# Two attention layers on one core: the last tile turned by TensorE, the value bias over 128 partitions, the last four blocks by halves

## What was changed

It has four parts.

- The last tile of each layer takes no trip through DRAM. ScalarE puts its adjacency rows in natural column order (`order_adj`), the exponentials are written in natural order, VectorE combines them in place, TensorE transposes the sixteen 128 by 128 squares into PSUM banks 0 to 3 (`turn_last`, ahead of the last quarter of mixing), and VectorE copies them out.
- The bias row of the values is a product of `ones` with a tile of 128 partitions, of which all but two are zero, instead of one over 2 partitions.
- The last group's last four blocks are mixed for the first half of the features and then for the second (`mix_last_blocks`); what follows is done by halves as well.
- At the start the product of the two biases stands behind the first queries (`fold_const`), there are seven more warming products, and some of VectorE's and ScalarE's steps change places.

```diff
+def by_copies(n):
+    return n % TILES != TILES - 1
...
-        bv_hl = sb("bv_hl", [2, LAYERS, D], F32R)
+        bv_hl = sb("bv_hl", [P, LAYERS, D], F32R)
...
# SyncE
             for n in range(ALL):
-                spread(n)
+                if by_copies(n):
+                    spread(n)
+                    sp.wait_ge(own_copied, COPIED[n] * BANDS)
+                else:
+                    sp.wait_ge(adj_ordered, n // TILES + 1)
                 if n + SLOTS < ALL:
-                    sp.wait_ge(own_copied, (n + 1) * BANDS)
                     load_adj(n + SLOTS)
...
# GpSimd
+            pool.memset(bv_hl[:].bitcast(F32), 0.0).then_inc(consts_made, 1)
...
# ScalarE
+                if n == TILES:
+                    act.wait_ge(last_turned, GROUP)
+                to, of = (probs_by_tile, scores) if by_copies(n) else (probs[:], psum[:, 0:CHUNKS].rearrange("p j n -> p (j n)"))
+                nc.scalar.activation(to, of, ACT.Exp, bias=exp_bias[:, n % 2:n % 2 + 1], scale=1.0,
...
+            def order_adj(n):
+                act.wait_ge(adj_loaded[n % SLOTS], BANDS * DMA * (n // SLOTS + 1))
+                act.wait_ge(tile_turned, (n - SLOTS + 1) * GROUP)
+                nc.scalar.activation(bands[:, n % SLOTS].rearrange("p b (t i c) -> p (b t) i c", t=GROUP, i=BANDS),
+                                     mix[:, n % SLOTS].rearrange("p (i t c) -> p t i c", i=BANDS, c=BAND),
+                                     ACT.Copy).then_inc(adj_ordered, 1)
...
             quarter(0, TILES - 1)
+            order_adj(TILES - 1)
             split_x1(0)
             softmax(TILES - 1)
-            copy_own(TILES - 1)
             quarter(0, TILES)
...
                 quarter(1, t)
+                if t == TILES - 1:
+                    order_adj(ALL - 1)
                 softmax(TILES + t)
-            copy_own(ALL - 1)
...
# VectorE
+                if not by_copies(n):
+                    dve.wait_ge(adj_ordered, n // TILES + 1)
+                    for c in range(CHUNKS):
+                        at = slice(c * BANK, (c + 1) * BANK)
+                        nc.vector.scalar_tensor_tensor(probs[:, at], probs[:, at], inv_sum[:, n % 2:n % 2 + 1],
+                                                       bands[:, n % SLOTS, c], ALU.mult, ALU.add).then_inc(combined, 1)
+                    return
...
+                if not by_copies(n):
+                    for q in range(GROUP):
+                        dve.wait_ge(last_turned, n // TILES * GROUP + q + 1)
+                        nc.vector.tensor_copy(piece(gg, k, q), psum[:, q, :]).then_inc(tile_turned, 1)
+                    return
...
+                    if gg == LAYERS * GROUPS - 1:
+                        dve.wait_ge(last_mixed, cc + 1)
...
             turn_tile(TILES - 2)
-            split_x1(1)
             keep_z(GROUPS - 2)
             turn_tile(TILES - 1)
+            split_x1(1)
             keep_q(GROUPS, first_pair)
...
# TensorE
-                            nc.tensor.matmul(bank_pair[:, k, 0:D], ones[0:2], bv_hl[:, layer], start=False, stop=False)
+                            nc.tensor.matmul(bank_pair[:, k, 0:D], ones[:], bv_hl[:, layer], start=False, stop=False)
...
+            def mix_last_blocks():
+                jj0 = LAYERS * GROUPS * BLOCKS - RING
+                for cc in range(CC):
+                    for jj in range(jj0, jj0 + RING):
+                        j = jj % BLOCKS
+                        for b in range(2):
+                            ...
+                            for a in range(2 - b):
+                                ins = nc.tensor.matmul(z_ps[:, cc, :], v_hl[:, a, j, cc * P:(cc + 1) * P],
+                                                       ring[:, jj % RING, b], start=False,
+                                                       stop=(j == BLOCKS - 1 and b == 1))
+                    ins.then_inc(last_mixed, 1)
+
+            def turn_last(n):
+                pe.wait_ge(exped, n + 1)
+                for q in range(GROUP):
+                    pe.wait_ge(combined, n * CHUNKS + q + 1)
+                    for part in range(QUARTER):
+                        j = q * QUARTER + part
+                        ins = nc.tensor.transpose(psum[:, q, part * P:(part + 1) * P], probs[:, j * P:(j + 1) * P], ident[:])
+                    ins.then_inc(last_turned, 1)
...
-            warm()
+            pe.wait_ge(consts_made, 1)
+            warm(WARM + 2)
             pe.wait_ge(ident_loaded, DMA)
             turn_weights(0)
+            warm(3)
             fold(0)
             fold_biases(0)
+            warm(2)
             queries(0, second_pair)
+            fold_const(0)
...
             j0 = BLOCKS * (GROUPS - 1)
+            turn_last(TILES - 1)
             for jj in range(j0 - QUARTER, j0):
                 mix_block(jj)
...
             j0 = BLOCKS * (LAYERS * GROUPS - 1)
+            turn_last(ALL - 1)
             for jj in range(j0 - QUARTER, j0):
                 mix_block(jj)
...
-            for jj in range(j0, j0 + BLOCKS):
+            for jj in range(j0, j0 + BLOCKS - RING):
                 mix_block(jj)
-            pe.wait_ge(z_kept, 2 * LAYERS * GROUPS)
+            mix_last_blocks()
             pe.wait_ge(y_added, 2 * (GROUPS - 1))
-            turn_rows(GROUPS - 1)
+            g = GROUPS - 1
+            for cc in range(CC):
+                pe.wait_ge(z_kept, 2 * (LAYERS * GROUPS - 1) + cc + 1)
+                for k in range(GROUP):
+                    ins = nc.tensor.transpose(first_pair[:, k // 2, k % 2 * D + cc * P:k % 2 * D + (cc + 1) * P],
+                                              x1T[:, cc, g * BANK + k * P:g * BANK + (k + 1) * P], ident[:])
+                    if cc == CC - 1 and k % 2 == 1:
+                        ins.then_inc(y_turned, 1)
```

More of the change, by code:

```diff
@@ L54 @@
 LO_BY_DVE = [sum(by_dve(k) for k in range(jj + 1)) for jj in range(LAYERS * GROUPS * BLOCKS)]
+def by_copies(n):
+    return n % TILES != TILES - 1
+COPIED = [sum(by_copies(k) for k in range(n + 1)) for n in range(ALL)]
+COPIED_OF_SLOT = [sum(by_copies(k) for k in range(n % SLOTS, n + 1, SLOTS)) for n in range(ALL)]
 LO_BY_POOL = [jj + 1 - LO_BY_DVE[jj] for jj in range(LAYERS * GROUPS * BLOCKS)]
@@ L151, in two_layer_attention @@
         x_loaded = [sem(f"x_loaded{i}") for i in range(CHUNKS)]
+        adj_ordered = sem("adj_ordered")
         adj_loaded = [sem(f"adj_loaded{i}") for i in range(SLOTS)]
@@ L160, in two_layer_attention @@
         w_turned, nat_hi, nat_lo = sem("w_turned"), sem("nat_hi"), sem("nat_lo")
-        folded, bias_folded = sem("folded"), sem("bias_folded")
+        folded, bias_folded, const_folded = sem("folded"), sem("bias_folded"), sem("const_folded")
         m_hi, m_lo, q_bias_made, row_const_made = (sem(n) for n in
@@ L172, in two_layer_attention @@
         exped, inverted, combined = sem("exped"), sem("inverted"), sem("combined")
-        tile_turned, mix_hi, mixed = sem("tile_turned"), sem("mix_hi"), sem("mixed")
-        pool_lo, dve_lo = sem("pool_lo"), sem("dve_lo")
+        tile_turned, last_turned, mix_hi, mixed = sem("tile_turned"), sem("last_turned"), sem("mix_hi"), sem("mixed")
+        pool_lo, dve_lo, last_mixed = sem("pool_lo"), sem("dve_lo"), sem("last_mixed")
         z_kept, y_turned, y_added = sem("z_kept"), sem("y_turned"), sem("y_added")
@@ L222, in spread @@
                 for i in range(CHUNKS):
-                    sp.wait_ge(bounced[i], len(others(i)) * DMA * (n + 1))
+                    sp.wait_ge(bounced[i], len(others(i)) * DMA * COPIED[n])
                     for at in others(i):
@@ L272, in _ @@
                     replace_rows(1)
-                    sp.wait_ge(own_copied, (ALL - 1) * BANDS)
                     for pair in range(2):
@@ L309, in _ @@
             split_x(2)
-            pool.wait_ge(consts_made, 3)
+            pool.wait_ge(consts_made, 4)
             for layer in range(LAYERS):
@@ L346, in keep_row_const @@
             def keep_row_const(layer):
-                act.wait_ge(bias_folded, layer + 1)
-                act.wait_ge(q_bias_made, layer + 1)
+                act.wait_ge(const_folded, layer + 1)
                 nc.scalar.activation(row_const[:, layer:layer + 1], bias_ps(layer)[:, 4:5], ACT.Copy,
@@ L423, in softmax @@
                     act.wait_ge(combined, n * CHUNKS)
-                nc.scalar.activation(probs_by_tile, scores, ACT.Exp, bias=exp_bias[:, n % 2:n % 2 + 1], scale=1.0,
+                if n == TILES:
+                    act.wait_ge(last_turned, GROUP)
+                to, of = (probs_by_tile, scores) if by_copies(n) else (probs[:], psum[:, 0:CHUNKS].rearrange("p j n -> p (j n)"))
+                nc.scalar.activation(to, of, ACT.Exp, bias=exp_bias[:, n % 2:n % 2 + 1], scale=1.0,
                                      accum_out=row_sum[:, n % 2:n % 2 + 1]).then_inc(exped, 1)
@@ L439, in quarter @@
                     copy_own(layer * TILES + t - 1)
+                else:
```

(63 more changed lines are left out.)

## The program it belongs to

```python
def _layer(x, cooccur, wq, bq, wk, bk, wv, bv, scale):
    q = x @ wq.T + bq
    k = x @ wk.T + bk
    v = x @ wv.T + bv
    att = softmax(einsum('ac,bc->ab', q, k) * scale, axis=-1)
    att = att + cooccur
    return relu(att @ v)

h = _layer(x, adj, wq0, bq0, wk0, bk0, wv0, bv0, scale) + (x @ wres.T + bres)
h = _layer(h, adj, wq1, bq1, wk1, bk1, wv1, bv1, scale) + h
out = layernorm(x + h)
```

## Where the time went without the edit

| what | before |
|---|---|
| median of 3 runs (lowest to highest) | 493.36 us (492.4 to 495.67) |
| the profiled execution's own time | 493.92 us |
| its span in the profile | 492.1 us |
| TensorE busy | 455.3 us (93%) |
| VectorE busy | 348.2 us (71%) |
| ScalarE busy | 260.3 us (53%) |
| GpSimd busy | 156.5 us (32%) |
| granted TensorE clock, mean | 0.968 of full speed |
| moved by DMA | 92.52 MB |

### Its profile

The page is one execution under the profiler, slowest core; times in us unless marked ns, Lnnn a source line. Parts: engine busy times, 40 slices in busy tenths (PEclk is TensorE's granted clock), DMA queues, the critical chain, the costliest instruction groups (busy, mean ns, idle before and its releaser), DMA issues.

```text
span 492.1 us, 6195 instructions
## 1 busy us (share of the span) xinstructions
PE 455.3 (93%) x2028; PEld 370.5 (75%) x2028; DVE 348.2 (71%) x630; ACT 260.3 (53%) x406; POOL 156.5 (32%) x139
## 2 busy tenths in 40 slices
PE   6999979999999999987999997999999999986991
PEld 6788868877888888865787875778888888764781
DVE  3646789764777778884525778886879889685744
ACT  5436645556556666774414654656556565464430
POOL 2100000443444444454520000153554454454451
PEclk9899989999999999999999997999999999989896
DMA  8908888876679888877000888878788886887312
GB/s 277 218 3 232 197 257 233 220 207 152 181 201 228 219 228 239 224 224 182 0 1 0 219 229 239 246 207 244 220 235 234 249 228 180 244 233 210 92 33 53
DMA packets 45633, 92.52 MB, mean 188 GB/s; under 512 B 9885, under 2 KB 15905, under 8 KB 41505
## 3 DMA queue, kind: packets, MB, share of 16 engines
q1 hardware_dynamic: 44384, 91.53, 68.6%
q10 hardware_dynamic: 1152, 0.60, 0.5%
q0 software_dynamic: 64, 0.00, 0.0%
HBM read 64.82 MB, written 27.26 MB: 187 GB/s over the span
## 4 chain that ended last, share of the span: by engine, by line
PE 51%; DVE 20%; DMA 12%; ACT 7%; SPq 4%; issue 4%; POOL 0%; POOLq 0%; DVEq 0%; ACTq 0%
PE psum L959 19%; PE psum L939 19%; DMA band_scratch<-mix 7%; DVE turned L665 6%; PE psum L919 5%; DVE chunk_max L622 5%; DVE mix L644 4%; DMA bands<-band_scratch 4%; ACT probs L424 3%; SPq L225 3%; ACT bands L433 3%; PE psum L909 3%; PE psum L892 2%; PE psum L923 2%; DMA turned<-wk0T 1%
## 5 line engine op out<-in xcount | busy, mean ns | idle before, releaser
L299 POOL TENSOR_TENSOR ring<-turned,ring 128x512 fp32r<-128x512 f32 x112 | 143.3, 1308 | 307.0 <-ACT ring L418 307.0
L939 PE MATMUL psum<-x_hl,q_hl 128*128 128x512 f32 x768 | 186.6, 399 | 8.5 <-ACT probs L424 8.5
L959 PE MATMUL psum<-ring,v_hl 128*128 128x512 f32 x768 | 183.4, 396 | 8.5 <-ACT ring L418 7.6
L939 PEld LDWEIGHTS psum<-x_hl,q_hl 128*128 128x128 f32 x768 | 147.4, 193 | 41.1 <-issue 10.1
L959 PEld LDWEIGHTS psum<-ring,v_hl 128*128 128x128 f32 x768 | 145.3, 191 | 42.0 <-ACT ring L418 6.1
L424 ACT ACTIVATE probs<-psum,exp_bias 128x2048 f32<-128x2048 f32 x32 | 63.1, 1971 | 95.4 <-DVE exp_bias L632 95.4
L433 ACT ACTIVATE bands<-mix 32x512 f32<-32x512 f32 x128 | 80.4, 628 | 26.7 <-DVE mix L644 24.4
L622 DVE TENSOR_REDUCE chunk_max<-psum 128x1 f32<-128x512 f32 x128 | 81.8, 679 | 17.0 <-PE psum L939 16.9
L644 DVE SCALAR_TENSOR_TENSOR mix<-probs,inv_sum,mix 128x512 f32<-128x512 f32 x128 | 87.7, 748 | 1.4 <-DVE inv_sum L637 0.3
L418 ACT ACTIVATE ring<-turned 128x512 fp32r<-128x512 f32 x128 | 72.3, 622 | 27.8 <-PE psum L959 18.9
L665 DVE STREAM_TRANSPOSE turned<-bands 128x512 f32<-128x512 f32 x128 | 79.5, 679 | 10.1 <-issue 7.8
(11 more groups left out here) (67 smaller groups left out, 187.5 us busy)
## 6 DMA issues: line engine op xcount, KB each, us to landing
mix<-adj SPq DMA_DIRECT2D x128, 256.0 KB, 5.5
band_scratch<-mix SPq DMA_DIRECT2D x64, 192.0 KB, 4.2
bands<-band_scratch SPq DMA_DIRECT2D x64, 192.0 KB, 2.9
band_scratch<-mix SPq DMA_DIRECT2D x64, 128.0 KB, 3.8
bands<-band_scratch SPq DMA_DIRECT2D x64, 128.0 KB, 2.8
band_scratch<-mix SPq DMA_DIRECT2D x64, 64.0 KB, 3.9
bands<-band_scratch SPq DMA_DIRECT2D x64, 64.0 KB, 2.7
turned<-x_columns SPq DMA_DIRECT2D x4, 512.0 KB, 7.5
```

Source lines behind the costliest of these rows:

```text
L299: pool.tensor_tensor(ring_block(jj, 1), turned_block(jj), ring_block(jj, 0).bitcast(F32), ALU.subtract).then_inc(pool_lo, 1)
L939: ins = nc.tensor.matmul(psum[:, c, :], q_hl[:, gg % 2, a, jc, t * P:(t + 1) * P], x_hl[:, b, jc, c * BANK:(c + 1) * BANK], start=(i == 0 ...
L959: ins = nc.tensor.matmul(z_ps[:, cc, :], v_hl[:, a, j, cc * P:(cc + 1) * P], ring[:, jj % RING, b], start=(j == 0 and b == 0 and a == 0), ...
```

## On the chip

New time over old: 0.9851, so faster.

| what | before | after |
|---|---|---|
| median (lowest to highest), 4 runs each | 494.51 us (492.4 to 496.62) | 485.86 us (482.97 to 487.58) |
| ratio, 95% interval | | 0.9851 (0.9806 to 0.9896) |
| the profiled execution's own time | 493.92 us | 487.58 us |
| its span | 492.1 us | 485.8 us |
| TensorE busy | 455.3 us | 445.7 us |

The ratio is a gain of 7.4 us (0.0149 of 494.51 us). The profiled execution of after is the slowest of its four, so the two traces differ by 6.3 us of span only.

The account below looks back on a forecast made before the run. TensorE, busy 93% of the span, was taken to set the pace across most of the kernel. Savings of 8.5 us for the value bias and 4.2 us for the rest summed to 12.7 us, giving 480.5 us, range 475 to 487.

Parts of the forecast that it names:

- 8.5 us for the bias product: Value products, both layers: 128 weight rows save 0.34 us per tile, 10.9 us over 32 tiles, partly lost in second layer's ramp.
- 4.2 us for the rest: Start, first layer's end, last transposes and halved tail together: everything forecast besides the value bias, 4.2 us.
- seven products at 0.88 us: One tile's values: six products and a 128-row bias product at a clean run's pace, 0.88 us instead of 1.22 us.
- 0.7 us for the moved constant: Kernel start: bias constant placed behind the queries removes 0.6 us of products and the operand wait, about 0.7 us.
- 1 us for the clock: Kernel start: added warm products save about 1 us of the 1.5 us lost at a clock averaging 0.62.
- First layer's end: TensorE's 2.12 us wait for the last tile: DRAM trip goes, VectorE's copies and ScalarE's first piece still queue; 0.5 us.
- The 96 last products: Second layer's end: sixteen transposes in idle time may spare some slow clock in products that took 23.65 us; 1 us.
- The tail by halves: Kernel end: z and half the last transposes run early, saving 1.0 us of a 1.38 us wait and 1.09 us.
- Named as a way to slower: Last softmax of each layer: ScalarE's reordering of the adjacency rows could hold it for 2.5 us.

## Afterwards

### Why the prediction was right in its direction and too large in its size

The forecast was 480.5 us, 12.9 us less than the median of before that it started from; measured were 485.86 us, 7.4 us less.

**The main cause of the gain is the bias product. The shortfall comes in about equal parts from what the ramps took back of its saving and from the other parts of the change.** The forecast's sum was 12.7 us: 8.5 us for the bias product and 4.2 us for the rest. Measured were 5.6 us with the bias product alone on the old kernel (ratio 0.9886, 0.9824 to 0.9947), and 1.7 us for the rest, with the bias back over two partitions in the changed kernel (ratio 0.9966, 0.9941 to 0.9992).

The work saved was larger than thought, not smaller. The bias product over two partitions lasted 0.38 us and the next product started 0.31 us behind it; over 128 partitions the next starts after 0.12 us. The starts around the old one were spread too: it came 0.21 us after the product ahead of it, and the second product behind it 0.22 us after the first, where all now follow at 0.12 us. Together that cuts a tile's values from 1.22 us to 0.84 us, 12.3 us over 32 tiles. (The forecast took the next product to begin only at the end of the bias product; in the trace it begins 0.07 us ahead of it. It also put seven products at 0.88 us, though seven at its 0.13 us each make 0.91 us.) The Trainium skill, TensorEngine Tiling (Array Packing), section Key Properties, says that changing the tiling mode drains TensorE; the trace shows the products around the two-partition product spread out in this way but still overlapping by 0.07 us, and no row says which mode it ran in, so it does not settle whether that is the reason.

**The step that failed most is the 8.5 us put down for the bias.** The interval of the run with it alone, 2.6 to 8.7 us, just reaches it; the difference that the bias product makes in the changed kernel, 5.7 us, does not (3.1 to 8.3 us, an estimate from the intervals of the two ratios). The step held that most values lie where TensorE never waits, so that only those of the second layer's ramp would be partly lost. The old kernel's trace already has it otherwise: in the first layer's ramp TensorE waited 1.54 us at 63.48 us, and then

```profile
68.47 7.20 PE L939 MATMUL psum<-x_hl,q_hl 128*128 128x512 f32 x24 [1.64 <-ACT probs L424]
...
111.38 3.02 PE L909 MATMUL psum<-x_hl,m_hl 128*128 128x512 f32 x12 [1.44 <-DVE v_hl L617]
```

Fourteen of that layer's sixteen tiles of values lie ahead of the last of these waits, and time saved ahead of a wait for another engine can come back as a longer wait. With the bias part alone, the first layer's exponentials led those of the old kernel by 2.05 us at the third tile and by 2.95 us at the sixteenth, though values for sixteen tiles, 6.1 us of savings, lay by then behind them (in the changed kernel 2.21 us and 2.46 us). TensorE's wait for VectorE's low part of the values rose from 1.44 us to 2.19 us, and the twelve query products after it took 4.61 us for 3.02 us; in the changed kernel the granted clock was 0.57 over 108 to 112 us. That slow stretch came in four of the five profiles with a wait of about 2.2 us there, and not in the one of the changed kernel with the rows loaded later (3.03 us); so it is part of the loss, but not of every execution. Over the whole span, the profile with the bias part alone has TensorE busy 10.2 us less than the old kernel's (445.1 us for 455.3) and idle 2.7 us longer (39.5 us for 36.8): of the 12.3 us about 2.1 us went into slower products (mean granted clock 0.961 for 0.968) and 2.7 us into waits. These two profiles are 7.5 us apart and the ratio says 5.6 us, so some 2 us of the loss are not located.

**In the second layer the changed kernel's lead fell from 9.95 us to 5.55 us in one tile.** The band trips in SyncE's queue came 5.0 us earlier than before, the scores 10 us earlier, and so a wait of 3.69 us for the turned tile arose. Three runs speak for it that the queue paces this ramp once TensorE is faster. With eight more transfers in it the changed kernel took 490.75 us for 485.86 (3.6 us slower by the ratios; their intervals allow 0.6 to 6.6 us). With the load of the rows of x (3.71 us of the queue) moved behind the ramp, the wait vanished from the trace, and the tile's first band stores came 1.4 us after VectorE began to combine it (291.61 to 292.97 us) and not 4.3 us (292.55 to 296.87 us); the time fell by 1.9 us to 483.0 us, with overlapping intervals, so the size of that gain is open. The same move on the old kernel changed nothing (ratio 0.9982, 0.9949 to 1.0015). The queue is not the whole of the new wait. With the bias alone, whose queue holds the same load, it was 0.68 us at this place: the stores began at the same time as in the changed kernel, but the turning that needs them came 2.5 us sooner. First the bias alone, then the changed kernel:

```profile
296.77 3.11 SPq L220 DMA_DIRECT2D band_scratch<-mix  x6
...
308.43 2.49 DVE L667 STREAM_TRANSPOSE turned<-bands 128x512 f32<-128x512 f32 x4 [1.90 <-issue]
```

```profile
296.87 3.28 SPq L228 DMA_DIRECT2D band_scratch<-mix  x6
...
310.95 2.49 DVE L705 STREAM_TRANSPOSE turned<-bands 128x512 f32<-128x512 f32 x4 [4.28 <-issue]
```

So most of the 3.0 us between the two waits is the transfers' own time, and no run shows whether that comes from the change or from the execution.

**The other parts were put at 4.2 us and are worth 1.7 us:** with the bias back over two partitions the changed kernel ran at 0.9966 of the old one (0.9941 to 0.9992), 0.4 to 2.9 us faster, so this sum failed as well, clear of the spread. By the traces:

- Start, forecast 0.7 us for the moved constant and 1 us for the clock. The residual products behind it began 0.5 us earlier (20.23 us for 20.73), but the two other kernels with the old start began them at 20.43 and 21.36 us, so the 0.5 us is no more than an indication. The clock gave nothing: the first twelve query products took 4.62 us, and 4.59 us before, and the granted clock over 16 to 20 us was 0.57 against 0.62. The warm products did shorten the folding products of the start (twelve in 1.70 us for 2.95 us), but then TensorE waited 2.00 us for VectorE's part of the folded weights, and the products behind that wait were slow again.
- A part that the forecast left out: the second layer's constant was moved behind the fifth tile too. There its products (0.50 us for four) stand in TensorE's way and the values wait 0.35 us for ScalarE's copy, where before they ran while TensorE waited for exponentials anyway. With the bias back over two partitions the kernel lost 1.0 us against the old one between the fifth and the sixth tile. This was read from traces; the run that should have undone it had a new wait of 7.44 us in it.
- First layer's end, forecast 0.5 us. The first mixing of the last group came 4.74 us earlier where the last tile's lead had been 2.46 us: 2.3 us, with ScalarE freed of its copies, GpSimd quicker in the quarter before (5.04 us for four splits against 6.08 us), and a wait of 1.39 us instead of 2.12 us. But behind it stood new waits of 0.79 us and 0.19 us. And the old kernel, with only the row load moved, had 1.39 us there of itself and ran the 72 products behind it in 17.09 us for 18.31 us; with only the bias changed it was 1.39 us and 17.13 us. So its share can't be told from the spread of this place, and a term of 0.5 us is not refuted.
- The 96 last products, forecast 1 us from a steadier clock: the last group's products took 22.9 us (452.00 to 474.89) for 23.65 us, 0.8 us less. All five profiles with the last tile turned by TensorE have 22.9 us. Of the three without it, two have 23.65 us (before and the bias alone; the granted clock was 0.66 over 456 to 460 us before, and 1.00 there after), and the old kernel with the row load moved has 22.88 us, just behind a slow stretch (24 products in 8.08 us, for 6.2 us before). So the term came out near its size, but no run changes the transposes alone.
- The tail by halves, forecast 1.0 us: the first sum of the last rows began 2.08 us after the last product before (480.77 to 482.85) and 1.26 us after (474.89 to 476.15): 0.8 us, near the forecast. From that sum to the end of the span it then took 9.65 us for 9.25 us, so that 0.4 us were left; why is not shown.
- Named as a way to slower, and seen: ScalarE's reordering of the last adjacency rows waited 3.08 us for their load and ran until 437.42 us, so the last tile's exponentials lost 1.3 us of lead (5.73 us to 4.42 us): what they need of VectorE (`exp_bias`) had been ready at 435.94 us. TensorE then waited 2.66 us for the rows combined from them. The next mixing came 5.1 us earlier than before, so about 0.6 us of the lead was lost at this place. In the four profiles of variants of the changed kernel this wait was 0 to 2.1 us.

The last of these readings rests on these rows of the changed kernel (start, length, idle before and what ended it):

```profile
435.50 1.92 ACT L462 ACTIVATE bands<-mix 128x2048 f32<-128x2048 f32 x1 [3.08 <-DMA mix<-adj]
...
435.67 0.27 DVE L658 TENSOR_SCALAR exp_bias<-neg_max,row_term 128x1 f32<-128x1 f32 x1
...
440.50 2.55 PE L1038 MATMUL psum<-ident,probs 128*128 128x128 f32 x16 [2.66 <-DVE probs L672]
```

### What to carry to other kernels

A saving on an engine that is 93% busy is not worth its length: it lasts until the next stage whose other engines or queues were only a little ahead, so go along the trace and ask of each stage how far its next supplier would be behind. The cheapest test of a suspected supplier is to lengthen it and to move other work out of its way, on both kernels, and to read the distance between two milestones in the trace as well as the time. A small operand is not always a small cost: a two-partition product between full ones cost more than a full one in its place.

### What was not expected of the hardware

- The bias product over 2 partitions took 0.38 us, with the next start after 0.31 us; over 128 partitions 0.28 us, with the next start after 0.12 us.
- Eight transfers of 32 rows each took 3.71 us of SyncE's queue into on-chip memory, and 5.19 us from DRAM to DRAM.
- After the same wait of about 2.2 us the next twelve products took 4.6 us in four profiles (in the changed kernel's at a granted clock of 0.57 over 108 to 112 us), and 3.03 us in a fifth (1.00); after a wait of 1.4 us, in the three others, 3.02 to 3.06 us.
